# Graph network on one core: when GpSimd looks up the inverse counts of the edges

## The diff under test

The look-ups in `inv_table` leave the relation stage. They are issued by GpSimd right behind its wait for the table's store, all 160 columns, straight into the place where the edge weights are read later. They come in two alternating pairs, each pair waiting for its own look-ups of the turn before, so four are under way. In the relation stage only `slot_table` is looked up: five indirect DMAs for four chunks where there were ten.

```diff
             pool.wait_ge(inv_store, 16)
+            for u in range(2):
+                pool.wait_ge(K.marked[u], all_marked[u])
+            for j in range(ECP):
+                u, turn = j // LOOKS % 2, j // (2 * LOOKS)
+                if j % LOOKS == 0 and turn > 0:
+                    pool.wait_ge(K.marked[u], all_marked[u] + 16 * LOOKS * turn)
+                pool.indirect_dma_start(out=edge_weight[:, j:j + 1], out_offset=None, in_=inv_table,
+                                        in_offset=bass.IndirectOffsetOnAxis(edge_inv[:, j:j + 1], 0)).then_inc(K.marked[u], 16)
+            for u in range(2):
+                pool.wait_ge(K.marked[u], all_marked[u] + 8 * ECP)
...
             def take_keys(j, n):
-                pool.tensor_copy(key_at[:, :, 0:n], keys[:, :, ds(j, n)]).then_inc(R.col_addr, 1)
+                pool.tensor_copy(key_at[:, 0:n], edge_slot[:, ds(j, n)]).then_inc(R.col_addr, 1)
 
             def look_up(m):
 
-                for a, tab in enumerate((slot_table, inv_table.bitcast(I32))):
-                    pool.indirect_dma_start(out=found[:, a, m:m + 1], out_offset=None, in_=tab,
-                                            in_offset=bass.IndirectOffsetOnAxis(key_at[:, a, m:m + 1], 0))\
-                        .then_inc(R.col_got, 16)
+                pool.indirect_dma_start(out=found[:, m:m + 1], out_offset=None, in_=slot_table,
+                                        in_offset=bass.IndirectOffsetOnAxis(key_at[:, m:m + 1], 0)).then_inc(R.col_got, 16)
...
-                            pool.wait_ge(R.col_got, 32 * PER * i + 32 * m)
+                            pool.wait_ge(R.col_got, 16 * PER * i + 16 * m)
...
-            dve.tensor_scalar(keys[:, 1, 0:ECP], work_f, 0.0, None, ALU.max).then_inc(pre.rec_ready, 1)
+            dve.tensor_scalar(edge_inv, work_f, 0.0, None, ALU.max).then_inc(pre.rec_ready, 1)
```

More of the change, by code:

```diff
@@ L23 @@
 RING = 4
+LOOKS = 2
 class EdgeSems:
@@ L241, in gnn_stack @@
         edge_words = max(3 * ECP, ECP + QMAX + 2)
-        table = sb("table", [P, edge_words + 2 * COLS], I32)
+        table = sb("table", [P, edge_words + COLS + 2 * ECP], I32)
         edge = table[:, 0:3 * ECP].bitcast(F32).rearrange("p (a n) -> p a n", a=3)
         quad_col = table[0:1, ECP:ECP + QMAX + 2]
-        keys = table[:, edge_words:edge_words + 2 * COLS].rearrange("p (a n) -> p a n", a=2)
-        edge_slot, edge_weight = keys[:, 0, :], keys[:, 1, :].bitcast(F32)
+        edge_slot = table[:, edge_words:edge_words + COLS]
+        edge_inv = table[:, edge_words + COLS:edge_words + COLS + ECP]
+        edge_weight = table[:, edge_words + COLS + ECP:edge_words + COLS + 2 * ECP].bitcast(F32)
         stage = sb("stage", [P, 32], I32)
@@ L387, in gnn_stack @@
         BH = NT // 2
+        all_marked = [16 * (2 * (EC // 8) + (EC % 8 > k) + (EC % 8 > k + 4)) for k in range(QUAD)]
         def tile_pairs(eng, body):
@@ L518, in _ @@
             for k in range(QUAD):
-                sp.wait_ge(K.marked[k], 16 * (2 * (EC // 8) + (EC % 8 > k) + (EC % 8 > k + 4)))
+                sp.wait_ge(K.marked[k], all_marked[k])
             sp.wait_ge(w_low, 2 * (w_no["L0b"] + 1))
@@ L631, in _ @@
                       allow_small_or_imprecise_dtypes=True).then_inc(pre.const, 1)
-            pool.memset(keys, 0).then_inc(pre.const, 1)
+            pool.memset(edge_slot, 0).then_inc(pre.const, 1)
             pool.wait_ge(pre.const, 11)
@@ L683, in gather @@
                                         in_offset=bass.IndirectOffsetOnAxis(stage[:, k:k + 1], 0)).then_inc(R.got[k], 16)
-            key_at = stage[:, RING:RING + 2 * PER].rearrange("p (a n) -> p a n", a=2)
-            found = stage[:, RING + 2 * PER:RING + 4 * PER].rearrange("p (a n) -> p a n", a=2)
+            key_at, found = stage[:, RING:RING + PER], stage[:, RING + PER:RING + 2 * PER]
             def take_keys(j, n):
-                pool.tensor_copy(key_at[:, :, 0:n], keys[:, :, ds(j, n)]).then_inc(R.col_addr, 1)
+                pool.tensor_copy(key_at[:, 0:n], edge_slot[:, ds(j, n)]).then_inc(R.col_addr, 1)
             def look_up(m):
-                for a, tab in enumerate((slot_table, inv_table.bitcast(I32))):
-                    pool.indirect_dma_start(out=found[:, a, m:m + 1], out_offset=None, in_=tab,
-                                            in_offset=bass.IndirectOffsetOnAxis(key_at[:, a, m:m + 1], 0))\
-                        .then_inc(R.col_got, 16)
+                pool.indirect_dma_start(out=found[:, m:m + 1], out_offset=None, in_=slot_table,
+                                        in_offset=bass.IndirectOffsetOnAxis(key_at[:, m:m + 1], 0)).then_inc(R.col_got, 16)
             def keep(j, n):
-                pool.tensor_copy(keys[:, :, ds(j, n)], found[:, :, 0:n]).then_inc(R.col_kept, 1)
+                pool.tensor_copy(edge_slot[:, ds(j, n)], found[:, 0:n]).then_inc(R.col_kept, 1)
             take_keys(0, PER)
@@ L731, in _ @@
                     if k == RING - 1:
-                        pool.wait_ge(R.col_got, 32 * PER * i + 32 * PER)
+                        pool.wait_ge(R.col_got, 16 * PER * i + 16 * PER)
                         pool.sem_inc(turn_taken, 1)
@@ L745, in _ @@
                 look_up(0)
-                pool.wait_ge(R.col_got, 32 * PER * fours + 32 * v + 32)
+                pool.wait_ge(R.col_got, 16 * PER * fours + 16 * v + 16)
                 pool.sem_inc(turn_taken, 1)
```

## What the kernel has to compute

```python
ones = jnp.ones((src.shape[0],), dtype=x.dtype)
seg = edge_type * n + dst
agg = jax.ops.segment_sum(x[src], seg, num_segments=N_REL * n)
cnt = jax.ops.segment_sum(ones, seg, num_segments=N_REL * n)
mean = agg.reshape(N_REL, n, -1) / jnp.maximum(cnt, 1.0).reshape(N_REL, n, 1)
h1 = jnp.einsum('rni,rio->no', mean, W_rel) + x @ W_root + b_rgcn
```

## Where the time went without the edit

| What | Before |
|---|---|
| Median time | 2659.74 us |
| Profiled execution, its own time | 2672.33 us |
| Its span | 2670.3 us |
| Busy: TensorE / VectorE / ScalarE / GpSimd | 87% / 57% / 40% / 37% |
| Mean granted TensorE clock (share of 2.4 GHz) | 0.959 |
| TensorE busy from 590 to 1560 us (the relation stage), clock | 944.62 of 970 us, 1.00 |
| One chunk on TensorE where nothing delays it (starts of the transposes at 1484.41, 1491.42, 1498.43 us) | 7.01 us |
| GpSimd's last mark before its idle time | 284.47 us, 1.42 us long |
| GpSimd busy from 300 to 400 and from 400 to 500 us | 0.00 and 0.00 us |
| GpSimd's next recorded gather in the window read | 579.07 us |
| Issue of an indirect DMA to the next where nothing is waited for (0.97 busy, 0.30 between) | 1.27 us |
| Last chunk's six transposes on TensorE; first message gather of the sum stage | 1567.17 us; 1587.61 us |

### Profiler output for the unedited kernel

One profiled execution on the slowest core, in us unless ns is written; L12 is line 12 of the kernel. 1 busy time (PEld: TensorE's weight loads), 2 busy tenths in 40 slices (PEclk: granted clock), 3 DMA queues, 4 the chain that ended last, 5 costly groups with the idle time before them and its releaser, 6 DMA issues.

```text
span 2670.3 us, 50501 instructions
## 1 busy us (share of the span) xinstructions
PE 2324.8 (87%) x13014; PEld 2170.6 (81%) x13015; DVE 1517.0 (57%) x2625; ACT 1071.1 (40%) x1833; POOL 985.0 (37%) x1138
## 2 busy tenths in 40 slices
PE   3777888879999999999999977779798979978799
PEld 1455778869999999999999965667697979968799
DVE  6655577654444344444443337778546776776534
ACT  3212422323444344444443335555332455356421
POOL 4776200025555555565655557877200000000000
PEclk9999999989999999999999988999899989989999
DMA  6000105345556556565555558777402010011103
GB/s 221 6 0 0 50 7 219 124 171 188 189 185 204 189 185 214 185 198 197 183 188 190 183 169 249 229 239 224 146 24 95 12 42 0 12 66 53 48 12 105
DMA packets 121824, 347.21 MB, mean 130 GB/s; under 512 B 30392, under 2 KB 31372, under 8 KB 121718
## 3 DMA queue, kind: packets, MB, share of 16 engines
q1 hardware_dynamic: 79973, 219.37, 23.4%
q0 software_dynamic: 41808, 127.32, 16.4%
HBM read 258.18 MB, written 92.26 MB: 131 GB/s over the span
## 4 chain that ended last, share of the span: by engine, by line
PE 34%; DMA 24%; issue 16%; DVE 12%; ACT 4%; POOL 4%; POOLq 3%; DVEq 2%; SPq 1%; ACTq 0%
PE ps L1551 15%; DMA stage<-inv_table,stage 12%; PE ps L1619 12%; PE ps L1685 4%; DMA land<-messages,stage 4%; DMA messages<-land 4%; DMA land<-in_L_gnn_W_rel 3%; POOL stage L693 1%; PE ps L1542 1%; DMA h_act<-h_table,stage 1%; POOLq L677 1%; POOL land L781 1%; DVE xw L1509 1%; DVE h_act L1136 1%; ACT land L873 1%
## 5 line engine op out<-in xcount | busy, mean ns | idle before, releaser
L1551 PE MATMUL ps<-w_a,h_t 128*128 128x384 f32 x4968 | 915.5, 341 | 9.2 <-issue 4.7
L1551 PEld LDWEIGHTS ps<-w_a,h_t 128*128 128x128 f32 x4968 | 868.6, 190 | 18.1 <-issue 11.1
L1619 PE MATMUL ps<-xw,agg_w 128*128 128x384 f32 x2800 | 524.1, 349 | 70.1 <-DVE agg_w L1158 35.1
L1619 PEld LDWEIGHTS ps<-xw,agg_w 128*128 128x128 f32 x2800 | 510.1, 196 | 80.8 <-issue 70.0
L1458 DVE TENSOR_TENSOR h_t<-ps,h_t 128x256 fp32r<-128x256 f32 x408 | 172.6, 423 | 515.4 <-ACT h_t L979 512.9
L1551 PE MATMUL ps<-xw,h_t 128*128 128x384 f32 x2448 | 453.2, 342 | 0.0
L1551 PEld LDWEIGHTS ps<-xw,h_t 128*128 128x128 f32 x2448 | 430.5, 188 | 0.0
L979 ACT ACTIVATE h_t<-ps 128x256 fp32r<-128x256 f32 x408 | 157.0, 385 | 548.5 <-PE ps L1551 413.1
L693 POOL DMA_INDIRECT stage<-slot_table,stage x171 | 177.5, 1038 | 265.5 <-DMA stage<-inv_table,stage 234.5
L781 POOL DMA_INDIRECT land<-messages,stage x184 | 217.9, 1184 | 66.5 <-issue 29.3
L1542 PE MATMUL ps<-ident,land 128*128 128x128 f32 x1176 | 166.6, 279 | 81.2 <-DVE land L1060 38.7
(11 more groups left out here) (223 smaller groups left out, 2136.2 us busy)
## 6 DMA issues: line engine op xcount, KB each, us to landing
land<-in_L_gnn_W_rel SPq DMA_DIRECT2D x198, 384.0 KB
messages<-land SPq DMA_DIRECT2D x136, 384.0 KB
land<-x_state SPq DMA_DIRECT2D x40, 384.0 KB, 3.1
messages<-land SPq DMA_DIRECT2D x9, 1536.0 KB, 17.0
land<-in_L_gnn_W SPq DMA_DIRECT2D x10, 1152.0 KB
x_state<-land SPq DMA_DIRECT2D x30, 384.0 KB, 2.3
adj<-x_state SPq DMA_DIRECT2D x10, 384.0 KB, 3.2
h_act<-x_state SPq DMA_DIRECT2D x1, 3840.0 KB, 13.3
```

Source lines behind the costliest of these rows:

```text
L1551: ins = pe.matmul(acc(h), h_t[:, a, k, :], w[:, b, k, h * HF:(h + 1) * HF], start=(k == 0 and a == 0 and b == 0), stop=(stop and k == KB - ...
L1619: ins = pe.matmul(ps[:, 2 + 2 * u + h, 0:wide], agg_w[:, a, b, :], xw[:, c, b, h * HF:h * HF + wide], start=first, stop=last, skip_group_c ...
```

## On the chip

The kernel now needs 0.86% more time.

| | Before | After |
|---|---|---|
| Median (16 runs each) | 2662.55 us (2651.99 to 2679.87) | 2689.99 us (2660.01 to 2702.14) |
| Profiled execution / its span | 2672.33 / 2670.3 us | 2681.41 / 2679.6 us |
| Mean granted TensorE clock | 0.959 | 0.956 |

The ratio after to before is 1.0086, with a 95% interval of 1.0057 to 1.0115: the kernel became slower, where 2634 us had been forecast.

The account below looks back on a forecast made before the run. GpSimd's loop was taken to pace the relation stage, with TensorE nearly the bound and becoming it after the change. 22 + 5 - 2 = 25 us, from 2659.7 to about 2634 us, 2620 to 2650 for 8 in 10.

Parts of the forecast that it names:

- GpSimd's loop paces the stage: Relation stage: GpSimd's look-up loop takes 29.0 us a turn against TensorE's 28.0, about 0.9 us a turn or 32 us.
- TensorE becomes the bound, 22 us back: Relation stage: with GpSimd relieved, TensorE sets the pace and 22 of its 25.0 us waiting for gathered rows come back.
- The rest of the relief is worth nothing: Relation stage: relief of GpSimd beyond the 0.9 us a turn by which it is too slow gains nothing.
- The early look-ups stay hidden: Before the relation stage: 160 look-ups end near 525 us, fills may add 10 to 15, before the gather at some 575.
- 5 us less at the stage's end: Relation stage's end: GpSimd trails TensorE's last transposes by 20 us to the first message gather; 5 us less expected.
- The rival named for the slow side: Early look-ups slowed threefold under fills end near 600 us, gathers begin 25 us late, time 2670 us; slower: 0.04.

## Review

### Why the prediction was wrong

**The main cause.** Before the change two serial loops of the relation stage had almost the same pace, GpSimd's and SyncE's. SyncE waits in turn for every message store and for the steps of each relation's matrix. The change relieved GpSimd's loop and left SyncE's as the pace, and it made SyncE's loop longer. The look-ups taken out had one side effect that helped: they kept GpSimd late, so that its next gather of 384 KB started a median of 3.4 us behind the start of VectorE's latest copy of rows. Without them GpSimd stands ready, the gather starts a median of 1.4 us behind the copy, as soon as its buffer is free, and more often just ahead of a store. With nothing changed but five register loads ahead of each gather, the changed kernel took 2654.65 us instead of 2685.36 us in the same comparison, 30.7 us less, and fell below the kernel before the change (ratio 0.9963, 0.9933 to 0.9994). The whole loss of the change was a ratio of 1.0086. With the loads the gathers again went out late, 135 of 136 two copies behind the one that frees their buffer (133 two or three behind before the change, 131 right behind it after). The stage fell to 964.1 us, though, well below the 987.1 us of before the change, so the loads do more than bring the old state back; whether the kernel before would have gained from them as well is not shown.

**"GpSimd's loop paces the stage": right in part.** A turn of its loop took 29.0 us against TensorE's 28.0, and TensorE waited 25.0 us for the copy of gathered rows. Of these, 16.3 us, 11 waits, fell between 1250 and 1560 us, and there VectorE's copy waited 21.4 us for GpSimd. The other 8.7 us, 7 waits, came earlier, where VectorE never waited for GpSimd, but ScalarE waited 11.1 us for SyncE. GpSimd is tied into a ring with VectorE, TensorE, ScalarE and SyncE, so a turn of 29.0 us does not tell which of them sets it. SyncE's row was not read: of the stage's 987.1 us it waited 593.5 us for landings and only 22.7 us for work. When the matrices were loaded to a sixth, which shortened the waits of both loops, the kernel before ran the stage in 954.9 us, close to TensorE's own 136 chunks of 7.01 us; the changed kernel took 954.8 us.

**"TensorE becomes the bound, 22 us back": wrong, and the step that failed.** TensorE's wait fell only from 25.0 to 23.6 us. What the change removed was the wait of VectorE for GpSimd, 21.4 us, which fell to nothing. GpSimd's wait for look-ups to land fell from 234.5 to 120.4 us as foreseen, and it now waited 336.8 us for the copy. But SyncE's loop took GpSimd's place: ScalarE's wait for SyncE to free an output buffer grew from 14.9 to 51.0 us, and the relation stage was 993.7 us where it had been 987.1 us.

**"The rest of the relief is worth nothing": wrong, it can cost.** That an idle GpSimd moves the gathers, and these the stores, was not in the sum. In the trace after the change a store whose nearest gather was issued up to 3 us ahead of it kept SyncE 3.9 us, any other one 2.5 us (3.8 and 2.8 us before); 90 of 136 stores had such a gather, and 44 before. The mean landing went from 3.15 to 3.44 us, times 136 is the 39 us by which SyncE's waits for stores grew. The matrices took back 23.5 us of it in that profile. The Trainium skill, in DMA: Bandwidth & Descriptors, section "Issuing engines are not separate DMA queues", says that DMAs started by scalar, sync or gpsimd run on the same 16 DMA engines and interleave. The trace after the change fits that: 3.9 against 2.5 us for one store of 384 KB, with a gather ahead of it or not. But this sorting of stores is a correlation, and in the kernel with the register loads it nearly vanishes (3.2 against 3.0 us). What was shown by a change of the kernel is that a delay of GpSimd ahead of its gathers moves the time. With it the stores landed in a mean of 3.05 us, and SyncE waited 560.3 us in all instead of 608.7.

**"The early look-ups stay hidden": right, their end later.** They ran from 296 to 552 us, forecast for 525 to 540 us, and the relation stage began 1.1 us earlier than before. Leaving them out gave no gain (ratio 1.0086, 1.0041 to 1.0130).

**"5 us less at the stage's end": right, from a misread row.** The forecast counted from the transposes to the gather at 1587.61 us, taken for the first message gather; the first one started at 1581.20 us, 14.0 us behind the transposes at 1567.17 us, which are those of the root term. After the change it started 5.6 us behind them. From the root transposes to the first product of the sum stage it took 16.5 us instead of 22.1.

**The range and the rival.** The rival named for the slow side was an overrun of the early look-ups, which did not happen. The real one, another engine's chain just behind the one relieved, was not named, and a chance of 0.04 for slower was far too low for a sum that had not asked what paces SyncE.

**What stays open.** The profiles do not carry the full difference of the medians. The first pair is 9.3 us apart, of which 6.6 us is in the relation stage and 9.1 us behind the sum stage, against some 22 to 27 us between medians; and both profiles after fell on quicker executions than the median. In the second the relation stage, 984.7 us, was even shorter than before. A run near its median, of the changed kernel without the early look-ups, had 1003.3 us there. Behind the sum stage, where no code differs, the ten profiles lie between 776.0 and 787.0 us. In the first pair the granted clock from 2500 to 2550 us was 0.93 before and 0.83 after. This is put down to nothing here. With a second look-up put back beside each one of the relation stage, the changed kernel did not return to its old stage (996.4 us): GpSimd still kept up with the copy. Why its runs lay as far apart as 2653.95 and 2706.92 us is open. So is by what path the delay shortens SyncE's landings.

### What to carry to other kernels

In a ring of engines, the period of each shows the pace of the slowest, so look for those whose waits for work are nearly nil, and count a sequencer that waits for each DMA to land as an engine. Here there were two, GpSimd with no wait for the copy and SyncE with 22.7 us, and relieving one left the other. Before work is taken off an engine that issues DMAs, ask when its next DMA will now start and whose transfer it will meet. If a serial chain of issue and wait is the pace, take waits out of that chain: without the waits between the matrix pieces the changed kernel took 2644.52 us (ratio 0.9937, 0.9906 to 0.9969).

### What the runs showed of the hardware

An engine that does nothing useful for a while can be worth 1%: five register loads of GpSimd ahead of each gather, 2.7 us on average where they showed as idle time (298.1 us, 109 times), shortened the kernel by 30.7 us. A gather and a store of 384 KB each, 190 GB/s and a DMA share of 0.58 on average over the stage, go with a store that took 3.9 us with a gather just ahead of it and 2.5 us without, far from full use of the DMA engines. That the meeting is the cause is not shown: with the register loads the two were 3.2 and 3.0 us. The six pieces of a matrix issued in one go made the stores' landings longer (474.6 us of waits instead of 405.5) and the kernel faster, because SyncE now waits for four landings a relation, one for each of its (typically four) stores, and no longer for the two steps between the pieces of a matrix.
